# A four-layer network on eight cores: the first layer's solutions summed in banks, residuals in one operation, experts moved in the queues

## Chip, cores and metric

The kernel runs on the 8 cores of one Trainium2 chip. Each core works on its own 256 tokens of width 128 (one sequence of the batch of 8) and exchanges nothing with the others. The time is the device time of one execution in microseconds, on the slowest core. All arithmetic is float32.

## The reference, cut to what matters

```python
x = x + layernorm(delta_net(layernorm(x)))      # L0_attn: 16 value heads, 8 key heads, width 64, conv of 4 taps
x = x + layernorm(ffn(layernorm(x)))            # L0_ffn: 128 -> 64 mids x 16 inner -> 128
x = x + layernorm(attention(layernorm(x)))      # L1_attn: 16 heads of 64, causal, relative bias
x = x + layernorm(experts(layernorm(x)))        # L1_ffn: 8 experts, the best 2 mixed

# delta_net, for each token:
S = S * exp(g)
delta = (v - S^T k) * beta
S = S + k delta^T
o = S^T q                                       # then o * silu(z), a norm per head, times W_out
# layernorm(x) = (x - mean) / sqrt(var + eps), with no weights
```

## The kernel before, in words

There is one program for each engine, written out by hand, and semaphores between them; the order of the work on each engine is the order of the code. PSUM is eight banks of 512 columns. `Banks` hands them out: `begin(name, at=bank)` makes TensorE wait until the bank's last reader is done, `filled(name)` counts a product ready, `used(name)` a bank read out. Tokens lie in two groups of 128 (g = 0, 1); in the first layer they lie in four spans of 64 (C = 0 to 3), each of two chunks of 32.

**First layer.** The recurrence over tokens is turned into matrices. Inside a chunk, VectorE inverts a triangular matrix for every head in 31 rounds (two operations each, lines 1349 and 1353, counted by `T_steps`). Meanwhile TensorE multiplies for the values (`values_in(first, tap)`, line 426: four taps, spans 0 and 1, then 2 and 3), the gate `z` (line 416) and the keys; ScalarE copies the results out (`keep_v`, `keep_z`, `tail_of_keys`), GpSimd scales weights and makes decays. Then two transposes (lines 1359, 1360) turn the inverses. TensorE makes the corner between the two chunks of a span in two products of 32x32 pieces (`cross_in`, line 492; `cross_out`, line 503), for span 0, span 1, and spans 2 and 3 together. VectorE joins the corner to the 64x64 inverse (`join`, line 1374), which releases `inverse`.

Span by span then: `from_values` (inverse times values, `w{C}`), `keys_on_state` and `queries_on_state` (line 528: keys and queries with the state S), `from_state` (`ts{C}`: the inverse, scaled by GpSimd in `scale_inverse` (line 919), times the copied `ks{C}`), and on VectorE `solve_span` (line 1401), which subtracts `ts{C}` from the copy of `w{C}` and releases `solved`. The result U goes into `to_state` (`ds{C}`), which VectorE adds to the state (`carry`, lines 1391 and 1394), and into `outputs_in` (`o{C}`), with matrices BQ that GpSimd makes (lines 936 and 938) from D_rows (a transpose on VectorE, line 1383) and D_second (line 1447). `scale_queries` (line 1408) and `gate` (lines 1416 to 1423) finish a span's output; `squares`, `sum_squares`, `roots` and `scale_heads` (line 1431) are the norm per head. All products of `of_spans` (line 513) are 16 instructions of 64x64 pieces; a pair of `keys_on_state` and `queries_on_state` has 16 too. The trace counts each matmul instruction twice. At last a group is turned (`tail_turn`), multiplied by W_out (`tail_out`, `delta{g}`), normed and added to `x_res`.

**Residuals.** A layer's output goes through `add_moments` (mean and variance from PSUM, lines 112 and 114), `run_root` on ScalarE (lines 118 and 120) and `add_output`: (x - mean) * rstd to a buffer (line 125), then an addition to `x_res` (line 1442). The next norm reads `x_res`.

**Mixture of experts.** For group g: logits (line 728), maximum, exponent, `moe_ranks` (seven small steps to the gates), `moe_experts` (line 735), `moe_mix` (eight operations, lines 1571 and 1574), the transposed gates and the bias product (`moe_gates`, `moe_shift`), `moe_out` (sum, norm, residual), and the store. Group 0 is computed while attention of group 1 ends.

## Time and profile before

| what | us |
|---|---|
| median of 2 runs | 186.93 (186.14 and 187.71) |
| the profiled execution | 184.93 |
| its span on the slowest core (core 4) | 183.0 |
| spans of the other cores | 176.5 to 180.9 |
| busy on core 4: TensorE / VectorE / ScalarE / GpSimd | 137.2 / 103.9 / 88.4 / 43.6 |

The profile is of one execution; times in it count from the start of its span on one core, core 4 where nothing else is said. The span and 1.93 us around it make the execution's own time. PE is TensorE's matmul, PEld its weight load, DVE is VectorE, ACT ScalarE, POOL GpSimd. A row of the timeline gives start, length, engine, line, operation, what it writes and reads, and in brackets how long the engine had been idle and who released it.

### The profile page before, as it was taken

To read this page: it belongs to the slowest core of one execution; us is meant where nothing else is said; L and a number is where in the kernel's file an instruction comes from. 1 tells how busy PE (TensorE), PEld (TensorE's weight loads), DVE (VectorE), ACT (ScalarE), POOL (GpSimd) and SP (SyncE) were. 2 spreads that over 40 slices of the span, in tenths; PEclk is the share of its full clock that TensorE was granted. 3 is DMA by queue.
4 is the path that set the end of the run, shared out by engine and by line. 5 is a ranking of instruction groups with operands and counts; after the bars stand their busy time and mean duration, and the time that the engine had idled before them with its cause. 6 is when DMAs were issued, how large, how long until landed. Compare 5 with 4: busy or idle time off the path is not lost.

```text
span 183.0 us, 4309 instructions; the slowest of 8 cores (176.5 to 183.0 us)
## 1 busy us (share of the span) xinstructions
PE 137.2 (75%) x1714; PEld 104.0 (57%) x1714; DVE 103.9 (57%) x297; ACT 88.4 (48%) x266; POOL 43.6 (24%) x40
## 2 busy tenths in 40 slices
PE   0780939983999799967375796897999878995390
PEld 0550805421256798866275695794897668784220
DVE  4298699999931566135973117147536554763473
ACT  4347197749019412813443254729933968404201
POOL 7000689999400259900000000000000000000000
PEclk9996596996599579978858579999999999999855
DMA  3999999005400000000000000000000000000000
GB/s 92 267 315 259 345 295 297 24 0 182 166 0 4 4 4 4 4 0 4 0 0 4 0 0 2 0 4 2 0 4 0 0 0 5 0 0 14 4 0 14
DMA packets 5415, 10.59 MB, mean 58 GB/s; under 512 B 1098, under 2 KB 3732, under 8 KB 5268
## 3 DMA queue, kind: packets, MB, share of 16 engines
q1 hardware_dynamic: 5396, 10.32, 18.3%
q8 instruction: 14, 0.23, 0.5%
q14 instruction: 5, 0.04, 0.1%
HBM read 10.19 MB, written 0.13 MB: 56 GB/s over the span
## 4 chain that ended last, share of the span: by engine, by line
PE 54%; DVE 13%; ACT 12%; issue 5%; POOL 1%; DVEq 0%; POOLq 0%; ACTq 0%
PE psum L426 10%; PE psum L513 8%; PE psum L699 6%; PE psum L601 3%; PE psum L651 3%; ACT yk_yq L1159 3%; PE psum L735 3%; PE psum L717 2%; PE psum L622 2%; ACT T_tiles L1034 2%; PE psum L528 2%; PE psum L339 2%; PE psum L503 2%; PE psum L437 2%; PE psum L675 2%
## 5 line engine op out<-in xcount | busy, mean ns | idle before, releaser
L426 PE MATMUL psum<-M_tiles,xnT_pad 128*64 128x512 f32 x64 | 18.2, 707 | 3.3 <-POOL M_tiles L886 3.3
L1159 ACT ACTIVATE yk_yq<-yk_yq,least 128x128 f32<-128x128 f32 (+1 forms) x32 | 14.2, 445 | 4.7 <-DVEq L1518 4.6
L513 PE MATMUL psum<-V,D 64*64 64x64 f32 x256 | 10.9, 245 | 3.1 <-DVE Z L1416 1.7
L1512 DVE CUSTOM_DVE_ANT_0 yk_yq<-psum,BK 128x128 f32<-128x128 f32 (+1 forms) x32 | 10.2, 354 | 4.5 <-PE psum L675 2.7
L426 PEld LDWEIGHTS psum<-M_tiles,xnT_pad 128*64 128x64 f32 x64 | 4.9, 159 | 12.8 <-issue 11.8
L513 PEld LDWEIGHTS psum<-V,D 64*64 64x64 f32 x256 | 9.9, 158 | 3.5 <-DVE Z L1416 1.8
L1353 DVE TENSOR_TENSOR psum<-psum,D 128x31 f32<-128x31 f32 (+15 forms) x31 | 10.8, 349 | 1.1
L699 PEld LDWEIGHTS psum<-D,T_tiles 128*128 128x128 f32 x96 | 11.1, 192 | 0.5 <-issue 0.5
L699 PE MATMUL psum<-D,T_tiles 128*128 128x64 f32 x96 | 11.2, 274 | 0.0
L1349 DVE TENSOR_TENSOR D<-D,psum 128x31 f32<-128x31 f32 (+15 forms) x31 | 10.5, 338 | 1.1
L886 POOL TENSOR_TENSOR M_tiles<-M_tiles,wqkv 128x1024 f32<-128x1024 f32 x4 | 9.3, 2362 | 0.3 <-POOLq L880 0.3
L651 PE MATMUL psum<-xnT_pad,wqkv 128*128 128x128 f32 x64 | 8.2, 280 | 1.2 <-ACT xnT_pad L953 1.2
L686 PE MATMUL psum<-ident,yk_yq 128*128 128x128 f32 x48 | 7.0, 276 | 2.0 <-ACT yk_yq L1159 2.0
L651 PEld LDWEIGHTS psum<-xnT_pad,wqkv 128*128 128x128 f32 x64 | 7.5, 192 | 1.8 <-ACT xnT_pad L953 1.6
L919 POOL TENSOR_TENSOR chunk_tiles<-D,head 128x512 f32<-128x512 f32 x3 | 4.2, 1385 | 16.7 <-DVEq L1378 16.7
L675 PE MATMUL psum<-D 64*128 64x128 f32 x96 | 7.0, 285 | 1.1 <-DVE D L1493 1.1
L339 PE MATMUL psum<-ident,xn 128*128 128x128 f32 x6 | 2.1, 343 | 7.6 <-DVE xn L125 7.6
L1168 ACT ACTIVATE T_tiles<-psum 128x256 f32<-128x256 f32 (+1 forms) x16 | 7.2, 478 | 0.5 <-PE psum L686 0.5
L1034 ACT ACTIVATE T_tiles<-psum,tail 128x64 f32<-128x64 f32 x32 | 6.8, 365 | 1.4 <-PE psum L437 1.4
L391 PE MATMUL psum<-yk_yq 64*32 64x64 f32 x128 | 3.9, 311 | 4.8 <-ACT yk_yq L992 4.8
L675 PEld LDWEIGHTS psum<-D 64*128 64x128 f32 x96 | 5.8, 187 | 2.7 <-DVE D L1493 1.3
L1493 DVE COPY D<-psum 128x512 f32<-128x512 f32 x6 | 4.1, 690 | 5.8 <-PE psum L651 5.5
(224 smaller groups left out, 322.3 us busy)
## 6 DMA issues: line engine op xcount, KB each, us to landing
M_tiles<-in_v_taps SPq DMA_DIRECT2D x1, 2048.0 KB, 12.7
BK<-in_distance_rows SPq DMA_DIRECT2D x1, 2048.0 KB, 21.2
wqkv<-in_wv SPq DMA_DIRECT2D x1, 512.0 KB, 5.1
wz<-in_wz SPq DMA_DIRECT2D x1, 512.0 KB, 13.5
win_rep<-in_win_rep SPq DMA_DIRECT2D x1, 512.0 KB
w_out<-in_wout_rep SPq DMA_DIRECT2D x1, 512.0 KB
wout<-in_wout SPq DMA_DIRECT2D x1, 512.0 KB, 14.1
BK<-in_wp SPq DMA_DIRECT2D x1, 512.0 KB, 14.3
```

What stands on the lines that cost most here:

```text
L426: last = nc.tensor.matmul(banks.tile(f"v{C}")[side(s), :], xnT_pad[:, C * SP + tap:(C + 1) * SP + tap], by_half(wv_taps[:, tap, :], s), st ...
L513: last = nc.tensor.matmul(ps(s)[:, own(n, r)], weights(s, n, r), right[side(s), own(n, r)], start=True, stop=True)
L651: last = nc.tensor.matmul(ps[:, j * PART:(j + 1) * PART], w[:, c:c + PART], axT[g][:], start=True, stop=True)
L675: last = nc.tensor.matmul(banks.tile(f"s{g}{i}")[:, c:c + PART], qT[g][at, tile, :], kT[b][at, tile, :], start=True, stop=True)
L699: last = nc.tensor.matmul(ps[:, head(n)], PT[:, m, b * PART:(b + 1) * PART], AV[b][:].rearrange("p j n -> p (j n)")[:, head(m)], start=(b ...
L886: nc.gpsimd.tensor_tensor(wv_taps[:, tap, :], wv_taps[:, tap, :], wqkv[:, 2 * KEYS:], ALU.mult).then_inc(v_scaled, 1)
L1034: last = nc.scalar.activation(K_tail[:, C, own(n, r)], banks.tile(f"keys{i}")[:, at:at + DK], ACT.Copy, scale=tail64[:, x:x + 1])
L1159: last = nc.scalar.activation(piece, piece, ACT.Exp, scale=-1.0, bias=least[j % AHEAD][:, e:e + 1], accum_out=sums[g][:, pair(j).start + 2 ...
L1168: nc.scalar.activation(PT[:, pair(j), cols], banks.tile(f"P{g}{j}")[:] .rearrange("p (e n) -> p e n", e=2)[:, :, cols], ACT.Copy).then_inc ...
L1349: nc.vector.tensor_tensor(part, B_ch[:, r, r + 1:CH].unsqueeze(1).to_broadcast(size), T_ch[:, 0:r + 1, r].unsqueeze(2).to_broadcast(size), ...
L1353: nc.vector.tensor_tensor(below, below, part, ALU.subtract).then_inc(T_steps, 1)
L1512: last = nc.vector.tensor_tensor_reduce(probs[j % AHEAD][:, e, 0:cols], banks.tile(name)[:, e * TOKENS:e * TOKENS + cols], bias[:, pair(j) ...
```

## The change

- Solutions: `from_values` and `from_state` now add into one bank, `u{C}`. ScalarE copies the state's part with a factor of -1 (`minus_KS`) and then the whole bank to U. `solve_span` and the copies `W` are gone, and so is the semaphore `solved`.
- Order: the first value products of spans 2 and 3 stand before `head_out`, without their wait for the solve; the others wait for later rounds. Corners are made per span, with `cross_in` of one and `cross_out` of another interleaved. On VectorE, D_rows and D_second stand before the joins, and the joins are four. On GpSimd the four BQ products stand before `scale_inverse`. `outputs_in(C)` follows `from_state(C+1)`, ahead of `to_state(C+1)`, with banks of their own. The gating of spans 2 and 3 and their squares stand behind the scaling of spans 0 and 1.
- Residuals: `x_res += y * rstd` in one operation; mean * rstd is summed in a column `shift` and subtracted from `x_res` before the last addition.
- Mixture: on TensorE `moe_experts(0)`, `moe_gates(0)` and `moe_shift(0)` stand behind the attention's output of group 1; on VectorE most of group 0's mixing, `moe_out(0)` and its addition stand behind group 1's `norm_m`; on ScalarE `norm_mo` of group 0 stands behind `moe_exp(1)`.

```diff
@@ tensor @@
+                values_in(2, 0)
                 ps = begin("head_out", at=4)
...
-                pe.wait_ge(T_steps, 2 + 2 * 17)
-                values_in(2, 0)
-                pe.wait_ge(T_steps, 2 + 2 * 20)
+                pe.wait_ge(T_steps, 2 + 2 * 23)
                 values_in(2, 1)
-                pe.wait_ge(T_steps, 2 + 2 * 23)
-                values_in(2, 2)
                 key_queries()
                 pe.wait_ge(T_steps, 2 + 2 * 26)
+                values_in(2, 2)
+                pe.wait_ge(T_steps, 2 + 2 * 28)
                 values_in(2, 3)
...
+                def of_spans(ps, weights, right, first=True, last_of=True):
...
+                                                    start=first and (n, r) == OWN_ORDER[0], stop=last_of and (n, r) == OWN_ORDER[-1])
...
                 def from_state(C):
-                    ps = begin(f"ts{C}", at=2)
+                    ps = banks.tile(f"u{C}")
...
+                corners(first=0)
+                corners(first=1)
+                corners(first=2, second=0)
+                corners(first=3, second=1)
                 from_values(0, 5)
-                cross_out(2, groups[2])
+                corners(second=2)
...
+                corners(second=3)
                 from_state(1)
+                outputs_in(0)
+                to_state(1)
                 from_values(2, 7)
-                to_state(1)
-                from_values(3, 5)
                 keys_on_state(2)
                 queries_on_state(2)
                 from_state(2)
-                outputs_in(0)
+                outputs_in(1)
                 to_state(2)
-                outputs_in(1)
+                from_values(3, 5)
...
-                moe_experts(0)
                 values(1, 1)
-                moe_gates(0)
-                moe_shift(0)
                 attn_turn(1)
                 attn_out(1)
+                moe_experts(0)
+                moe_gates(0)
                 moe_norm(1)
+                moe_shift(0)
@@ scalar @@
-                    evacuate(f"ks{C}", KS)
+                    evacuate(f"ks{C}", minus_KS, scale=-1.0)
...
+                evacuate("u3", U[:, 3, :])
                 roots(0)
-                squares(2)
                 roots(1)
-                squares(3)
                 keep_turned(0)
                 keep_turned(1)
+                squares(2)
+                squares(3)
@@ vector @@
-                    norm.run_output(dve, g, delta[g][:], banks.tile(name)[:, 0:WIDTH]).then_inc(banks.used(name), 1)
+                    nc.vector.scalar_tensor_tensor(x_res[:, g, :], banks.tile(name)[:, 0:WIDTH], norm.rstd[g][:], x_res[:, g, :],
+                                                   ALU.mult, ALU.add).then_inc(banks.used(name), 1)
                     dve.wait_ge(*banks.used_at(name))
-                    nc.vector.tensor_tensor(x_res[:, g, :], x_res[:, g, :], delta[g][:], ALU.add).then_inc(res, 1)
+                    dve.sem_inc(res, 1)
...
+                        last = nc.vector.scalar_tensor_tensor(shift[g][:], norm.mv[g][:, 0:1], norm.rstd[g][:], shift[g][:],
+                                                              ALU.mult, ALU.add)
...
+                def moe_add(g):
...
+                    nc.vector.tensor_scalar(x_res[:, g, :], x_res[:, g, :], shift[g][:], None, ALU.subtract).then_inc(shifted, 1)
```

What each engine issues, at three places. First VectorE from the second transpose of the inverses (L1360 before, L1364 after) to the first addition to the state. Before:

```order
L1360 STREAM_TRANSPOSE D<-psum 128x32x32
L1374 SCALAR_TENSOR_TENSOR D<-psum,of_chunk,D 128x8x32 x2
L1383 STREAM_TRANSPOSE chunk_tiles<-chunk_tiles 128x32x32
L1374 SCALAR_TENSOR_TENSOR D<-psum,of_chunk,D 128x8x32 x2
L1391 COPY T_tiles<-psum 128x512
L1447 SCALAR_TENSOR_TENSOR T_tiles<-chunk_tiles,of_chunk,T_tiles 128x1024
L1401 TENSOR_TENSOR V<-T_tiles,psum 128x512
```

and now:

```order
L1364 STREAM_TRANSPOSE D<-psum 128x32x32
L1369 STREAM_TRANSPOSE chunk_tiles<-chunk_tiles 128x32x32
L1372 SCALAR_TENSOR_TENSOR T_tiles<-chunk_tiles,of_chunk,T_tiles 128x1024
L1383 SCALAR_TENSOR_TENSOR D<-psum,of_chunk,D 128x8x32 x3
L1397 COPY T_tiles<-psum 128x512
L1407 TENSOR_TENSOR T_tiles<-psum,head_out 128x512
L1383 SCALAR_TENSOR_TENSOR D<-psum,of_chunk,D 128x8x32
```

D_rows (L1383 before, L1369 after) and D_second (L1447, L1372) moved ahead of the joins (L1374, L1383), and the fourth join behind the first `scale_queries` (L1407).

Second, TensorE in the recurrence, from `to_state(0)` on. T_tiles as the stationary side is K_tail (`to_state`), D is the inverse or BQ, chunk_tiles the scaled inverse (`from_state`). Before:

```order
L513 MATMUL psum<-V,T_tiles 64x64 x16
L513 MATMUL psum<-V,D 64x64 x16
L528 MATMUL psum<-T_tiles,yk_yq 64x128 x16
L513 MATMUL psum<-M_tiles,chunk_tiles 64x64 x16
L513 MATMUL psum<-V,D 64x64 x16
L513 MATMUL psum<-V,T_tiles 64x64 x16
L513 MATMUL psum<-V,D 64x64 x16
L528 MATMUL psum<-T_tiles,yk_yq 64x128 x16
```

and now:

```order
L515 MATMUL psum<-V,T_tiles 64x64 x16
L515 MATMUL psum<-V,D 64x64 x16
L534 MATMUL psum<-T_tiles,yk_yq 64x128 x16
L502 MATMUL psum<-D,chunk_tiles 32x32 x16
L515 MATMUL psum<-M_tiles,chunk_tiles 64x64 x16
L515 MATMUL psum<-V,D 64x64 x16
L515 MATMUL psum<-V,T_tiles 64x64 x16
L515 MATMUL psum<-V,D 64x64 x16
L534 MATMUL psum<-T_tiles,yk_yq 64x128 x16
```

The group behind `from_state(1)` is now `outputs_in(0)`, where `from_values(2)` stood; the one behind `to_state(1)` is `from_values(2)`; and the corners of span 3 (L502) stand in between.

Third, VectorE in the mixture, from the first group's last gate step. Before:

```order
L1561 TENSOR_SCALAR gates<-chosen,row_sum 128x8
L1571 TENSOR_SCALAR mixed<-psum,gates 128x128 x2
L1574 SCALAR_TENSOR_TENSOR mixed<-psum,gates,mixed 128x128 x6
L1523 RECIPROCAL recip<-sums 128x8
L1527 TENSOR_TENSOR M_tiles<-psum,recip 128x512
L1582 TENSOR_TENSOR mixed<-mixed,psum 128x128
L1585 TENSOR_TENSOR mixed<-mixed 128x128
```

and now, from the second group's `norm_m` statistics:

```order
L1455 SCALAR_TENSOR_TENSOR shift<-n_attn_out_mv,n_attn_out_rstd,shift 128x1
L1583 TENSOR_SCALAR mixed<-psum,gates 128x128 x2
L125 TENSOR_SCALAR xn<-x_res,n_moe_mv,n_moe_rstd 128x128
L1586 SCALAR_TENSOR_TENSOR mixed<-psum,gates,mixed 128x128 x6
L1554 TENSOR_REDUCE row_max<-psum 128x1
L1555 TENSOR_SCALAR prob<-psum,row_max 128x8
L1595 TENSOR_TENSOR mixed<-mixed,psum 128x128
L1598 TENSOR_TENSOR mixed<-mixed 128x128
```

The first group's eight mixing operations and its sum have moved from ahead of the second group's attention output to behind its last norm.

## Rows read from the trace of the kernel before

**Rows 1.** The page: its head, TensorE's part 1, and the clock in 40 slices
```profile
span 183.0 us, 4309 instructions; the slowest of 8 cores (176.5 to 183.0 us)
...
PE 137.2 (75%) x1714; PEld 104.0 (57%) x1714; DVE 103.9 (57%) x297; ACT 88.4 (48%) x266; POOL 43.6 (24%) x40
...
PEclk9996596996599579978858579999999999999855
```

**Rows 2.** Windows of core 4 (busy by engine, clock, DMA share, GB/s)
```profile
58.00:66.00 8.00, 6.86 (x215) 6.50 (x208) 3.93 (x5) 3.67 (x8) 1.58 (x2) 0.61 0.02 4
```

**Rows 3.** Windows of core 1, the same stretch
```profile
58.00:66.00 8.00, 7.46 (x238) 6.93 (x234) 6.23 (x7) 2.02 (x5) 6.08 (x5) 1.00 0.02 6
```

**Rows 4.** Timeline, the end of the solve and the start of the recurrence
```profile
44.13 0.42 PE L470 MATMUL psum<-head,ident 64*64 64x32 f32 x4 [3.61 <-ACT Z L1023]
...
50.14 1.95 DVE L1360 STREAM_TRANSPOSE D<-psum 128x1024 f32<-128x1024 f32 x1
...
54.28 1.94 PE L426 MATMUL psum<-M_tiles,xnT_pad 128*64 128x512 f32 x8
...
58.82 0.48 DVE L1374 SCALAR_TENSOR_TENSOR D<-psum,of_chunk,D 128x256 f32<-128x256 f32 x1 [6.73 <-PE psum L503]
...
60.60 1.97 PE L513 MATMUL psum<-V,D 64*64 64x64 f32 x32
```

**Rows 5.** Timeline, VectorE and GpSimd operations on SBUF
```profile
23.68 1.22 DVE L1339 TENSOR_TENSOR D<-D,chunk_tiles 128x1024 f32<-128x1024 f32 x1
...
61.34 2.08 DVE L1383 STREAM_TRANSPOSE chunk_tiles<-chunk_tiles 128x1024 f32<-128x1024 f32 x1
...
67.19 1.06 POOL L925 TENSOR_TENSOR M_tiles<-T_tiles,span_decay 128x512 f32<-128x512 f32 x1 [0.66 <-DVEq L1396]
...
67.28 2.05 DVE L1447 SCALAR_TENSOR_TENSOR T_tiles<-chunk_tiles,of_chunk,T_tiles 128x1024 f32<-128x1024 f32 x1 [0.22 <-DVE T_tiles L1391]
...
68.21 2.04 POOL L919 TENSOR_TENSOR chunk_tiles<-D,head 128x512 f32<-128x512 f32 x1
```

**Rows 6.** Timeline, the recurrence, the end of the layer, a copy with a factor
```profile
69.13 1.15 PE L513 MATMUL psum<-M_tiles,chunk_tiles 64*64 64x64 f32 x32 [0.28 <-ACT M_tiles L953]
...
73.28 1.59 PE L528 MATMUL psum<-T_tiles,yk_yq 64*64 64x128 f32 x32
...
75.15 0.97 PE L513 MATMUL psum<-M_tiles,chunk_tiles 64*64 64x64 f32 x26 [0.28 <-ACT M_tiles L953]
...
79.32 0.69 DVE L1416 TENSOR_TENSOR Z<-psum,Z 128x512 f32<-128x512 f32 x1 [0.21 <-DVE T_tiles L1394]
...
91.00 1.29 DVE L1431 TENSOR_TENSOR Z<-Z,rms 128x512 f32<-128x512 f32 x2
...
134.27 0.60 ACT L953 ACTIVATE D<-psum 128x512 f32<-128x512 f32 x1 [1.40 <-PE psum L651]
```

**Rows 7.** Timeline, the first residual
```profile
97.89 0.30 DVE L112 BATCH_NORM_STATS2 n_delta_stats<-psum 128x6 f32<-128x128 f32 x1 [1.79 <-PE psum L601]
...
99.08 0.41 DVE L125 TENSOR_SCALAR delta<-psum,n_delta_mv,n_delta_rstd 128x128 f32<-128x128 f32 x1 [0.67 <-ACT n_delta_rstd L120]
99.52 0.29 DVE L1442 TENSOR_TENSOR x_res<-x_res,delta 128x128 f32<-128x128 f32 x1
```

**Rows 8.** Timeline, the mixture of experts
```profile
159.06 3.68 PE L699 MATMUL psum<-D,T_tiles 128*128 128x64 f32 x32
...
160.76 1.13 DVE L1574 SCALAR_TENSOR_TENSOR mixed<-psum,gates,mixed 128x128 f32<-128x128 f32 x4 [0.21 <-DVE mixed L1574]
...
165.62 1.07 ACT L953 ACTIVATE M_tiles<-psum 128x512 f32<-128x512 f32 x2
...
168.34 0.30 DVE L112 BATCH_NORM_STATS2 n_attn_out_stats<-psum 128x6 f32<-128x128 f32 x1 [1.85 <-PE psum L717]
...
171.48 0.35 DVE L125 TENSOR_SCALAR xn<-x_res,n_moe_mv,n_moe_rstd 128x128 f32<-128x128 f32 x1 [0.67 <-ACT n_moe_rstd L120]
```

**Rows 9.** Window of the last norm to the last addition, as rows 2
```profile
171.48:181.08 9.60, 5.80 (x11) 2.34 (x11) 6.08 (x24) 1.25 (x5) 0.00 (x0) 0.55 0.01 2
```

More of the change, by code:

```diff
@@ L211, in sandwich @@
         delta = [sb(f"delta{g}", [PART, WIDTH]) for g in range(2)]
+        shift = [sb(f"shift{g}", [PART, 1]) for g in range(2)]
         fxn = axn = mxn = [xn[:, g, :] for g in range(2)]
@@ L481, in _ @@
                 values_in(2, 3)
-                def cross_in(i, spans):
-                    ps = begin(f"cross_in{i}", at=(5, 6, 7)[i])
-                    for C in spans:
-                        for x, (r, n) in enumerate((r, n) for r in range(REP) for n in range(KT)):
-                            at = ((C - spans[0]) * OWN_HEADS + x) * CH
-                            for s in range(SIDES):
-                                last = nc.tensor.matmul(ps[quad(2 * s + 1), at:at + CH], kk_cross[quad(2 * s), lane(r, n, C), :],
-                                                        T_rows[quad(2 * s), lane(r, n, C), :], start=True, stop=True)
-                    last.then_inc(banks.filled(f"cross_in{i}"), 1)
@@ L508, in of_spans, with corners @@
-                def of_spans(ps, weights, right):
+                def corners(first=None, second=None):
+                    if first is not None:
+                        ps_in = begin(f"cross_in{first}", at=(5, 6, 7, 0)[first])
+                    if second is not None:
+                        ps_out = begin(f"cross_out{second}", at=(4, 2, 3, 1)[second])
+                        pe.wait_ge(T_turned, 2)
+                        pe.wait_ge(*banks.used_at(f"cross_in{second}"))
+                    for x, (r, n) in enumerate((r, n) for r in range(REP) for n in range(KT)):
+                        at = slice(x * CH, (x + 1) * CH)
+                        for s in range(SIDES):
+                            upper, lower = quad(2 * s), quad(2 * s + 1)
+                            if first is not None:
+                                last_in = nc.tensor.matmul(ps_in[lower, at], kk_cross[upper, lane(r, n, first), :],
+                                                           T_rows[upper, lane(r, n, first), :], start=True, stop=True)
+                            if second is not None:
+                                last_out = nc.tensor.matmul(ps_out[upper, at], Z_cross[lower, second, at],
+                                                            TT[lower, lane(r, n, second), :], start=True, stop=True)
+                    if first is not None:
+                        last_in.then_inc(banks.filled(f"cross_in{first}"), 1)
+                    if second is not None:
+                        last_out.then_inc(banks.filled(f"cross_out{second}"), 1)
@@ L523, in on_state @@
+                    if C == 0:
+                        last.then_inc(banks.filled(f"u{C}"), 1)
                 def on_state(name, C, at, keys, out):
@@ L938, in _ @@
                     nc.gpsimd.tensor_tensor(BQ[:, at, CH:SP], kq_kept[:, :, CH:SP], D_second[:, at, :], ALU.mult).then_inc(queries, 1)
+                for C in (1, 2):
+                    scale_inverse(C)
+                keep_state(1)
+                scale_inverse(3)
                 keep_state(2)
@@ L1059, in _, with keep_cross @@
                 keep_v(3)
-                def keep_cross(i, first, last):
-                    evacuate(f"cross_in{i}", Z_cross[:, first:last].rearrange("p C n -> p (C n)"), (last - first) * OWN_HEADS * CH)
+                def keep_cross(C):
+                    evacuate(f"cross_in{C}", Z_cross[:, C, :], OWN_HEADS * CH)
                 def spread_inverse(first, last):
@@ L1245, in _ @@
                 keep(1, 7)
-                moe_gates(0)
-                norm_mo.run_root(act, 0)
                 attn_turn(1, 0)
@@ L1362, in _, with join @@
                 dve.sem_inc(T_turned, 1)
[L1364 to L1376 removed]
+                dve.wait_ge(q_conv, TAPS - 1)
+                nc.vector.transpose(blocks_turned(D_rows), D_ch[:].rearrange("p j i -> p i j")).then_inc(D_turned, 1)
+                dve.wait_ge(D_turned, 1)
+                dve.wait_ge(crossed_keys, 1)
+                nc.vector.scalar_tensor_tensor(D_second, D_rows, of_chunk[:, 1:2], D_cross, ALU.mult, ALU.add).then_inc(D_turned, 1)
+                def join(C):
+                    name = f"cross_out{C}"
+                    dve.wait_ge(*banks.filled_at(name))
+                    dve.wait_ge(halves, (2, 4, 6, 6)[C])
+                    right = by_span(T64, C, C + 1)[:, 0, :, CH:SP]
+                    ps = banks.tile(name)[:, 0:OWN_HEADS * CH]
+                    nc.vector.scalar_tensor_tensor(right, ps.rearrange("p (x i) -> p x i", i=CH), of_chunk[:, 2:3], right,
+                                                   ALU.mult, ALU.add).then_inc(banks.used(name), 1)
                     dve.wait_ge(*banks.used_at(name))
                     dve.sem_inc(inverse, 1)
[L1380 to L1384 removed]
+                join(0)
+                join(1)
+                join(2)
                 def carry(C):
```

182 lines of the change are left out of this document (77 added, 105 removed).

## The prediction, made before the changed kernel ran

> **What bounds the kernel now.** I read the page's first part, then the windows, then the timeline of the slowest core (core 4) piece by piece, since an average over stages says little here. TensorE is the busiest engine, 137.2 of 183.0 us, yet it is not full, and its granted clock falls several times in the first 110 us and in the last 15 [rows 1]: every layer norm, every step of the recurrence and the end of the mixture stage is a chain in which one engine waits for another. The reader should see three things. Two cores in the same stretch run at different clocks: from 58 to 66 us core 4 was granted 0.61 of full speed, most of it at the lower level, 1.2 GHz [rows 2], core 1 1.00, that is 2.4 GHz [rows 3]. The eight spans, 176.5 to 183.0 us, differ mostly by such spells, and the slowest core is the time. Second, after the triangular solve on VectorE (second transpose from 50.14 us, 1.95 long) TensorE is still busy with products for the values, held up by a wait of 3.61 us at 44.13; the first piece of the inverse is joined only at 58.82 [rows 4]. Third, in every step of the recurrence TensorE stands still for ScalarE's copy of the state's part (0.28 us before the group at 69.13) [rows 6], then for VectorE's subtraction.
>
> **The start of the first layer.** The first of the last four groups of value products no longer stands behind ScalarE's copy of z2 and no longer waits for the solve, so the 3.61 us of waiting is used. On TensorE I get: `head_out` at about 42.3, then the wait for 23 rounds of the solve, about 43.3, then three value groups of 1.94 and the key-query products at twice 1.04 (below), so about 51.2, against 56.2 before [rows 4]. The 32x32 corner products follow, 64 in, 64 out, some 3.3 us, to 54.5. But VectorE now does the transpose of `D_rows` (2.08) and `D_second` before the first join. The second is the place where a row needs reading: L1447 took 2.05 us, beside a GpSimd operation on SBUF (L925) that had started 0.09 us earlier and took 1.06; GpSimd's next, L919 of the same size, took 2.04 and ended 0.92 us after L1447 [rows 5]. So the two engines took turns. An operation on two SBUF tensors of the same size that ran with little beside it, L1339, took 1.22. Now both engines are released by the same transpose; VectorE needs no signal from another engine and should start first, so I take 1.22, and GpSimd's product (1.3 us, an estimate from 1.06) comes after. Bounds: 1.22 and, with GpSimd first, 2.5. The join (0.48) then ends at 50.14+1.95+2.08+1.22+0.48 and gaps = 56.0 us, against 59.3: **-3.3**. What hid the two operations before was VectorE's waiting in the recurrence; that cover is gone, but without them the join would come only about 2 us earlier.
>
> The Trainium skill, SBUF — State Buffer, "Who interferes with whom", says that VectorE operations with two SBUF inputs and GpSimd operations that read SBUF exclude each other for the whole instruction, the one that starts first winning. By that rule the trace agrees (2.04 instead of 1.06), and if GpSimd wins, the join ends 1.3 us later, as in the rival below.
>
> **The recurrence.** Removed: the copies of w1, w2 and w3 (0.60 each, as the row at 134.27), VectorE's three subtractions (0.69) with the round trip between PSUM, ScalarE and VectorE. Added: ScalarE copies the summed bank once per span (0.60), and the state's copy changes its sign, which I cost at nothing, since a bank's copy with a factor, the attention's queries at 134.27, took 0.60 too [rows 6]. The wait "solution ready" is now on that copy; behind it on TensorE stands the next `to_state`, and one output product is placed in front to fill it. Paces at full clock: a group of 16 instructions per 1.04 us (four from 69.13 to 73.28), a pair of products with the state 1.59 us and 1.87 from its start to the product on the copied result (73.28 to 75.15) [rows 6]. From the join to the first solution copied is 2.1 us. Then 13 groups (3 from values, 3 from the state, 3 to it, 4 outputs), 13 x 1.04 = 13.5; pairs 1.87 + 1.87, and 2.2 for the first, which has corners behind it: 5.9. So the last output ends 21.5 us after the join, at 77.5. I find no other wait in it: bank of output 2 is freed by the gating of span 0, at about 66.5, needed at 75.7. GpSimd does four products (5.1 us) first and `scale_inverse` from about 60.5; it is needed at 62.5.
>
> The end of the layer is then VectorE's. The scaling of span 0 needs its root, which stands on ScalarE behind the last solution's copy: about 21.0 us after the join. Behind it come 2 scalings (1.29), 4 gating operations of 0.69, 2 sums (estimated like the scalings, 1.3), the small bias row (an estimate of 0.3), 2 scalings (1.29) [rows 6], with gaps 7.0 us: so the norm of `delta0`, which VectorE takes only after all four spans, starts 28.0 us after the join, at 84.0; TensorE has the product ready at about 83. "First spans finished first" is thus only half used: group 1's scaling is ahead of group 0's norm in VectorE's queue.
>
> **The clock.** TensorE has nothing to do from about 54.5 to 56.1. Core 4 had a shorter gap at this step, between the corners and the join at 58.82, and then ran at the lower level, core 1 did not [rows 2, 3]. I take one such spell. Its price: 16 instructions take 1.97 instead of 1.15 us [rows 4, 6]; three and a half groups are on the path in it, with part of it under the copy: 2.4. So `delta0` at 86.4 against 97.89 [rows 7]: **-11.5**. Bounds of the spell: 0, and 5 for two.
>
> **The residuals.** From L125 (99.08) through L1442 (99.52) to the next at 99.85 is 0.77 us [rows 7]. One operation takes 0.34 to 0.41 plus a gap of 0.03, so 0.33 to 0.40 goes; I take 0.35. The small shift operation lies under ScalarE's roots (0.67 of waiting for VectorE), and the final subtraction too. On the path are `delta0`, `delta1`, ffn1 and attn0: **-1.4**. The other two lie beside the experts or are counted below. Bounds -0.7 and -1.6.
>
> **The end.** TensorE does the values of group 1 before the experts: they start 1.6 us earlier than 159.06. ScalarE's copies of the turned output no longer wait behind `norm_mo` (165.62), so the product starts at about 163.2 instead of behind the first of these two copies, and the norm at 165.3 instead of 168.34; with the one-operation residual, and two mixing operations squeezed in before it, `xn` comes at 168.25 instead of 171.48 [rows 8]: -3.2. But group 0's rest now stands in VectorE's queue behind that point: 6 mixing operations (4 took 1.13, so 1.75), 4 of `moe_out(0)` and 3 of `moe_add(0)`, each like the 0.29 to 0.41 of the residual [rows 7], 1.2 and 1.0: 3.95 us. From 171.48 to its last addition VectorE was busy 6.08 of 9.60 us [rows 9]; of the 3.52 idle, 0.67 for the root stays and some 0.65 are gaps of 0.03 between operations, and the other 2.2 (waits for logits, exponent, experts, bias) I let be filled. Given back: 1.7. Together **-1.5**. Bounds -3.0 and 0.
>
> **Sum.** Core 4: -11.5-1.4-1.5 = -14.4, from the profiled execution's 184.93 (span 183.0 plus 1.93) to 170.5. That execution is 2.0 below the median of the two runs, 186.93, so a median of about 172.5; on the cores that had fewer spells before, less is gained, but they started up to 6.5 us lower [rows 1], and one of them will be the slowest, for which I add 0.5: **173.0 us**.
>
> **The rivals.**
> - Full clock throughout (A). TensorE is denser than before, and core 1 kept 2.4 GHz at this step [rows 3]. Against it: the new gap is longer, and one core of eight is enough. -2.4: 170.6 us.
> - A second spell and GpSimd first (B). Core 4 fell twice between 55 and 85 us in the old kernel [rows 1], and which engine wins the turn is a race of about 0.1 us. +1.3+2.4: 176.7 us.
> - The gain is a tenth of what I add up (C): the recurrence keeps waiting once per step, because the copy of the summed bank (1.2 us from first product to copy, 0.6 long) is later than the one group placed before `to_state`, and GpSimd's `scale_inverse`, now behind 5.1 us of products, is late as well. Three steps of 2 us, the GpSimd product 2, and a norm behind VectorE 2: 183 us, no change that is measurable. The paces above speak against it.
> - Slower (D). TensorE stays at 1.2 GHz from 43 us to the last output. Price: 14 groups at +0.82 = 11.5, three pairs at +1.3 = 3.9 (their rate by the same ratio of 1.97 to 1.15), corners 1.1, less 2.4 counted: 14.1; three value groups (+1.7 each) and the key-query products (+1.8), less 1.4 of slack: 5.5. 192.6 us. It decides from about 14 of these 19.6 us, that is when over two thirds of the stretch run at the lower level; core 4's row of clocks has it for under half of its stretch [rows 1], and TensorE now idles less.
> - That the change does not do what it says: group 0 is not ahead in VectorE's queue. This is already in the sum.
>
> **How the numbers follow.** Forecast 0.50, A 0.18, B 0.24, C 0.05, D 0.03. Within 2% of 186.93, about what a measurement of this kernel can tell from no change, means 183.2 to 190.7. Faster: forecast, A and B, 0.92; same 0.05; slower 0.03. Range: A with its lower bounds, 168.5, to B with the upper bounds of the end and the residuals, 179.5.
>
> **What would show it.** Right: the first join ends near 56 us, `D_second` takes about 1.2 and not 2.05 us, groups of the recurrence follow without waits over 0.5 us, `delta0`'s norm starts 28 us after the join (30.4 with a spell) and right behind `scale_heads`, the second `xn` of the mixture stage near 11 us before the end. Wrong: TensorE late with the corners, waits before `to_state` or `from_state`, ScalarE late with the roots, or TensorE ending last at the end where I have VectorE.

## The result and the profile after

The changed kernel takes 171.21 us, the median of 11 runs (lowest 170.28), against 185.95 us, the median of 10 runs of the kernel before beside them. The ratio is 0.918, with a 95% interval of 0.914 to 0.922: faster by 8.2%. Forecast were 173.0 us, 168.5 to 179.5. The profiled execution took 170.53 us, with a span of 168.6 us. One execution of the changed kernel (186.80 us), and one each of two kernels below (corners split, 184.42, and GpSimd adds, 185.28), stand in the medians but not in the ratios or in the counts of spans: in them all four cores of one die had a mean clock of 0.75 to 0.80 and spans of 174.9 to 184.7 us.

The page of the changed kernel, against [rows 1]: its head, the engines' busy time, TensorE's clock in 40 slices, and the first line of the chain that ended last.

```profile
span 168.6 us, 4313 instructions; the slowest of 8 cores (166.8 to 168.6 us)
...
PE 126.8 (75%) x1714; PEld 96.7 (57%) x1714; DVE 99.6 (59%) x296; ACT 88.3 (52%) x267; POOL 43.7 (26%) x40
...
PEclk9998579999699759999998799999999999999985
...
PE 46%; DVE 32%; ACT 12%; issue 6%; DMA 1%; DVEq 0%; ACTq 0%
```

TensorE has the same 1714 products and is busy 10 us less; its mean granted clock on core 4 rose from 0.859 to 0.922, so more of them ran at full clock. The spans of the cores now lie within 1.8 us; before, within 6.5.

The timeline of core 4 from the solve to the recurrence, against [rows 4] and, for the two operations on SBUF, [rows 5].

```profile
43.30 3.60 PE L427 MATMUL psum<-M_tiles,xnT_pad 128*64 128x512 f32 x8 [2.33 <-DVE psum L1357]
...
52.17 2.06 DVE L1369 STREAM_TRANSPOSE chunk_tiles<-chunk_tiles 128x1024 f32<-128x1024 f32 x1
54.27 1.29 DVE L1372 SCALAR_TENSOR_TENSOR T_tiles<-chunk_tiles,of_chunk,T_tiles 128x1024 f32<-128x1024 f32 x1
55.47 0.48 DVE L1383 SCALAR_TENSOR_TENSOR D<-psum,of_chunk,D 128x256 f32<-128x256 f32 x1
...
54.38 2.30 POOL L937 TENSOR_TENSOR D<-T_tiles,chunk_tiles 128x512 f32<-128x512 f32 x1 [6.61 <-DVE chunk_tiles L1369]
...
57.20 0.26 PE L502 MATMUL psum<-D,chunk_tiles 32*32 32x32 f32 x2 [2.06 <-issue]
57.40 1.97 PE L515 MATMUL psum<-V,D 64*64 64x64 f32 x32
```

Three things are to be seen. The first join ends at 55.95 (55.47 and 0.48). `D_second` started 0.11 us ahead of GpSimd's product and took 1.29; the product took 2.30. (All eight cores show that order, 0.10 to 0.11 us apart.) And the first product on the inverse starts at 57.40, 1.45 behind the join that should release it: ahead of it in TensorE's queue the last pair of corner products waits 2.06 us for nothing that the profile shows. The kernel before had the same in small, behind a join that ended at 59.30, and I had read over it:

```profile
60.41 0.25 PE L503 MATMUL psum<-D,chunk_tiles 32*32 32x32 f32 x1 [1.14 <-issue]
```

The same core at the layer's end (VectorE), against [rows 7].

```profile
85.51 1.29 DVE L1430 TENSOR_TENSOR Z<-Z,rms 128x512 f32<-128x512 f32 x2
86.72 0.29 DVE L112 BATCH_NORM_STATS2 n_delta_stats<-psum 128x6 f32<-128x128 f32 x1
...
87.90 0.35 DVE L1441 SCALAR_TENSOR_TENSOR x_res<-psum,n_delta_rstd,x_res 128x128 f32<-128x128 f32 x1 [0.67 <-ACT n_delta_rstd L120]
88.39 0.29 DVE L112 BATCH_NORM_STATS2 n_ffn_stats<-x_res 128x6 f32<-128x128 f32 x1
```

And the end of the kernel, against [rows 8, 9].

```profile
152.33 0.30 DVE L112 BATCH_NORM_STATS2 n_attn_out_stats<-psum 128x6 f32<-128x128 f32 x1 [3.15 <-PE psum L722]
...
155.20 0.35 DVE L125 TENSOR_SCALAR xn<-x_res,n_moe_mv,n_moe_rstd 128x128 f32<-128x128 f32 x1
...
166.31 0.29 DVE L1610 TENSOR_TENSOR x_res<-x_res,delta 128x128 f32<-128x128 f32 x1
```

The norms of the attention's output and of `delta` end a stage each, so the first statistics row of each makes a milestone. All in us; the columns are differences between start times (the join: its end; the last column: to the end of the last addition).

| core 4 | join ends | to delta0 | to delta1 | to attn0 | to attn1 | to second xn | to last addition |
|---|---|---|---|---|---|---|---|
| before | 59.30 | 38.59 | 10.75 | 38.85 | 20.85 | 3.14 | 9.60 |
| changed | 55.95 | 30.77 | 9.46 | 38.70 | 17.45 | 2.87 | 11.40 |
| difference | -3.35 | -7.82 | -1.29 | -0.15 | -3.40 | -0.27 | +1.80 |

The sum is -14.5, the span's change -14.4. Not all of it is the edit: core 4 was the core with the most low clock before. From the join to delta0 the quickest cores took 35.70 us (core 0) before and 28.40 (core 3) after, 7.3 less; and from delta0 to delta1, where core 4 gained 1.29, seven cores took 9.48 to 9.75 before, and two of the changed kernel's cores took 10.5.

### The profile page after: what moved, and what is told of

The parts are those of the page before. It is cut to its first block, busy times and chain, and to the rows that moved or that the text cites. A ratio compares the mean times of both kernels' runs of the same rounds, so it can differ in the third digit from the quotient of the medians.

```text
span 168.6 us, 4313 instructions; the slowest of 8 cores (166.8 to 168.6 us)
## 1 busy us (share of the span) xinstructions
PE 126.8 (75%) x1714; PEld 96.7 (57%) x1714; DVE 99.6 (59%) x296; ACT 88.3 (52%) x267; POOL 43.7 (26%) x40
## 4 chain that ended last, share of the span: by engine, by line
PE 46%; DVE 32%; ACT 12%; issue 6%; DMA 1%; DVEq 0%; ACTq 0%
PE psum L515 9%; PE psum L704 6%; DVE psum L1357 5%; DVE D L1353 5%; PE psum L427 4%; PE psum L656 4%; ACT yk_yq L1163 3%; DVE yk_yq L1289 3%; PE psum L722 2%; PE psum L639 2%; PE psum L534 2%; PE psum L627 2%; DVE mixed L1586 2%; DVE yk_yq L1524 2%; PE psum L680 2%
## 5 line engine op out<-in xcount | busy, mean ns | idle before, releaser
L427 PE MATMUL psum<-M_tiles,xnT_pad 128*64 128x512 f32 x64 | 16.8, 656 | 5.6 <-POOL M_tiles L891 3.2
L704 PE MATMUL psum<-D,T_tiles 128*128 128x64 f32 x96 | 11.2, 274 | 0.0
L1353 DVE TENSOR_TENSOR D<-D,psum 128x31 f32<-128x31 f32 (+15 forms) x31 | 10.5, 338 | 1.1
L958 ACT ACTIVATE M_tiles<-psum 128x512 f32<-128x512 f32 x7 | 4.0, 592 | 11.3 <-PE psum L534 7.6
L691 PEld LDWEIGHTS psum<-ident,yk_yq 128*128 128x128 f32 x48 | 5.4, 143 | 3.3 <-issue 3.2
L1143 ACT ACTIVATE T_tiles<-psum,ffn_shift,ffn_cols 128x128 f32<-128x128 f32 x16 | 6.0, 464 | 2.1 <-PE psum L627 2.1
```

The source lines that it names most:

```text
L427: last = nc.tensor.matmul(banks.tile(f"v{C}")[side(s), :], xnT_pad[:, C * SP + tap:(C + 1) * SP + tap], by_half(wv_taps[:, tap, :], s), st ...
L691: last = nc.tensor.transpose(ps[:, e * TOKENS + b * PART:e * TOKENS + (b + 1) * PART], probs[j % AHEAD][:, e, c], ident[:])
L704: last = nc.tensor.matmul(ps[:, head(n)], PT[:, m, b * PART:(b + 1) * PART], AV[b][:].rearrange("p j n -> p (j n)")[:, head(m)], start=(b ...
L1353: nc.vector.tensor_tensor(part, B_ch[:, r, r + 1:CH].unsqueeze(1).to_broadcast(size), T_ch[:, 0:r + 1, r].unsqueeze(2).to_broadcast(size), ...
```

## The experiments

Twelve kernels were run, each beside the kernel before. The first three take the change apart; the fourth is a first test of the value products.

**Residuals alone.** The kernel before, with the changed `add_output`, `add_shift` and the final subtraction:

```diff
-                    norm.run_output(dve, g, delta[g][:], banks.tile(name)[:, 0:WIDTH]).then_inc(banks.used(name), 1)
+                    nc.vector.scalar_tensor_tensor(x_res[:, g, :], banks.tile(name)[:, 0:WIDTH], norm.rstd[g][:], x_res[:, g, :],
+                                                   ALU.mult, ALU.add).then_inc(banks.used(name), 1)
```

> The kernel before with only the one-operation residuals (and their shift operations). Prediction's sum: 1.4 us less than before (0.35 at delta0, delta1, ffn1, attn0), so about 184.5 against 186. By the profile of the changed kernel, where xn of the first norm came 0.28 us sooner behind its residual instead of 0.35: 1.1 less. Rival: the second group's residuals stand beside other work, and only two of the four count: 0.6 less.

Measured: 189.57 against 186.55 us, a ratio of 1.018 with an interval of 1.004 to 1.032: no gain, and whether it is slower by 2% is unclear. Neither expectation had that. By milestones the edit itself gains: on cores at full clock 0.3 from delta1 to attn0 (38.83 to 38.51), 0.01 from attn0 to attn1 (20.84), 0.27 to the second `xn`. But three of the profile's eight cores took 25.5 us from attn0 to attn1 instead of 20.84, with low clock right behind a pause of TensorE in the attention (before: one core, 23.9); below this is called the fall. Two more took 22.3 and 22.4, with low clock only near the end of the stretch. The windows of one of the three (core 7: length, busy by engine, clock, DMA share, GB/s):

```profile
138.00:140.00 2.00, 1.77 (x20) 1.44 (x16) 1.49 (x9) 1.63 (x7) 0.00 (x0) 1.00 0.00 0
140.00:162.00 22.00, 20.05 (x130) 17.36 (x128) 9.75 (x45) 13.00 (x43) 0.00 (x0) 0.77 0.00 1
```

**The end alone.** The kernel before, with the new order of the mixture stage on three engines:

```diff
-                moe_experts(0)
                 values(1, 1)
-                moe_gates(0)
-                moe_shift(0)
                 attn_turn(1)
                 attn_out(1)
+                moe_experts(0)
+                moe_gates(0)
...
```

> The kernel before with only the new order of the mixture stage (values, turn and output of group 1 ahead of the experts of group 0; group 0's mixing behind the norm of group 1). Prediction's sum: the second xn of that stage 3.2 us sooner, 1.7 given back on VectorE: 1.5 us less than before. Rival: VectorE, which holds all of what was moved, gives back everything: 0 to 0.5 less.

Measured: 189.42 us, in runs from 186.22 to 194.69, too scattered for a verdict; in its profile core 0 took 25.8 us from attn0 to attn1, the same fall. The other seven took 17.5 instead of 20.86 (-3.36), and 11.06 instead of 9.2 to 9.74 from `xn` to the last addition. So the milestones confirm both halves of the term: -3.4 and about +1.4 (another 0.34 is the shift's subtraction, which comes with the residuals).

**The first layer alone.** The changed kernel with residuals and mixture as before.

> The changed kernel with residuals and mixture stage as before, that is the first layer's part alone. Prediction's sum: 11.5 us less than before, so about 174.5. Rival (the three parts need each other, or the last two are worth more than their terms): 10 or less. If the three parts alone add up to what the changed kernel gains (about 15), they are independent.

Measured: 175.23 against 186.55 us, 0.939 (0.927 to 0.951): 11.3 us less, forecast 11.5. So the first layer's part is shown to carry most of the gain. No run parts the summed banks from the new order inside it. The changed kernel's further 4 us are 2.3 in the median core span (170.0 to 167.7), and the rest the slowest core: three of this kernel's eight profiled cores took 23.9 us from attn0 to attn1.

**Values earlier.**

```diff
-                pe.wait_ge(T_steps, 2 + 2 * 23)
+                pe.wait_ge(T_steps, 2 + 2 * 17)
                 values_in(2, 1)
```

> The changed kernel, but the second of the last four groups of value products waits for round 17 of the solve, not 23. In the changed kernel TensorE stood 2.33 us there, the group behind it ran at the lower clock, and the corner products began at 52.4 on core 4. They ended in a pause of 2.06 us before the last pair of corners, released by nothing the profile shows, and the first product on the inverse came at 57.40 though its join had ended at 55.95; on the cores that began the corners early (core 3: 50.4) it came 0.15 to 0.2 us behind the join. Theory: the pause is TensorE waiting for its own instructions, a fixed 2.3 to 2.7 us behind an instruction packet that the corners trigger; with corners 1.5 to 2 us earlier it lies under the join, and the product starts at 56.1 to 56.3: 1.2 us less than the changed kernel on its slowest core. Rival: the pause follows the join (released by it), so nothing changes: 0. Second rival: a longer wait before the corners lets the clock fall more: 0.5 to 1 more.

Measured: on seven cores the corners began at 50.3 to 50.4 and the first product on the inverse at 56.03 to 56.25 (core 6: 51.3 and 57.05), 0.16 behind the join (0.24 on core 4), where the changed kernel's slowest core had 57.40; the 1.2 us are there. Two executions took 170.01 and 170.23 us, 0.3 to 1.2 below the changed kernel's medians. But four took 179.35 to 179.93, for a median of 179.49: one or two of the eight cores fell in the attention. Core 0 (span 177.9 us), then core 1 (166.7) of the same execution:

```profile
138.00:140.00 2.00, 1.49 (x8) 1.24 (x9) 1.03 (x5) 1.22 (x6) 0.00 (x0) 0.84 0.00 0
140.00:162.00 22.00, 22.00 (x100) 20.84 (x100) 4.46 (x18) 6.14 (x17) 0.00 (x0) 0.50 0.00 0
```

```profile
138.00:140.00 2.00, 2.00 (x20) 2.00 (x20) 1.08 (x6) 1.60 (x6) 0.00 (x0) 1.00 0.01 4
140.00:162.00 22.00, 15.72 (x102) 11.56 (x101) 12.97 (x52) 6.88 (x22) 0.00 (x0) 0.96 0.01 3
```

Core 0 is busy 22.00 of 22.00 us and stays at 1.2 GHz. The fall costs 10 us, two thirds of what the whole change brought. On both cores TensorE had stood about 1.4 us just before (from 136.98 and 135.50), for ScalarE's exponents.

The next four kernels ask whether that fall is chance, and put prices on three steps.

**The changed kernel again.** No edit.

> The changed kernel itself, again. In its first 12 executions no core of an undisturbed die was above 169.7 us. In the kernel whose value products came earlier 6 of 48 core spans were 178 us: TensorE fell to 1.2 GHz behind its 1.4 us pause between the two groups of the attention and stayed there for over 20 us. Theory: that fall is a matter of small shifts in time that the edit brought, and the changed kernel stays free of it: all spans 166 to 170, about 171.2 us. Rival: it is a matter of the chip or of chance, and appears here too: some spans near 178, a time near 180 in some executions.

Measured: 170.52 us, all 48 spans 166.2 to 169.2. The theory held: with the other 11 executions of the changed kernel, no span near 178 in 136.

**The norm of delta0 ahead.**

```diff
-                scale_heads(2)
-                scale_heads(3)
...
                 add_moments(norm_delta, 0, "delta0")
+                scale_heads(2)
+                scale_heads(3)
```

> The changed kernel with the norm of delta0 ahead of the scaling of spans 2 and 3 in VectorE's queue. The prediction called the change half used because group 0's norm stands behind these two operations (1.29 us). tail_out(0) ends at 84.9 on core 4, the norm began at 86.72 right behind them. Theory: the norm begins at about 85.4, group 0's chain to its FFN is 1.2 us shorter, and since TensorE waits for it (2.46 us before the transposes at 89.98) the whole gains 0.5 to 1.2 us. Rival: group 1's turn (TensorE waited 1.39 us for the scaling at 86.26) comes 0.5 us later and delta1 sets the pace: 0, or up to 0.5 more.

Measured: three executions 170.65 to 171.09 us, three near 180 (4 of 48 spans near 178), on the same chip where the changed kernel, run again beside it, had none. The rival held. Counted from the start of `scale_heads(0)` on core 4, the norm of delta0 begins 5.65 instead of 6.86 us later, `xn` 9.46 instead of 9.72 (it then waits for its root, 1.10 instead of 0.57), and delta1 16.37 instead of 16.32. "First spans only half used" was a true reading without a price.

**Corners split.**

```diff
-                corners(first=3, second=1)
+                corners(first=3)
                 from_values(0, 5)
+                corners(second=1)
```

> The changed kernel with the second half of the last interleaved corner products behind the first product on the inverse, so that 64 fewer instructions of TensorE (32 weight loads, 32 products) stand before that product. Theory (TensorE waits for its own instructions): the pause comes after the same number of instructions, so it now falls behind the first product on the inverse has begun, or within it; the first of its products starts 0.1 to 0.3 us behind the join (56.1 to 56.3) on every core, but the group is interrupted. Total: within 0.7 us of the changed kernel. Rival (the pause belongs to the last pair of corners, or to whatever stands before a product that waits): it stays as it is, directly before the first product on the inverse, and this comes at 57.2 to 57.4 on the late cores.

Measured: on all eight cores the first product now starts 0.15 to 0.16 us behind the join, also on core 6, whose join ended late, at 56.65. Core 6, then core 1:

```profile
56.17 0.48 DVE L1384 SCALAR_TENSOR_TENSOR D<-psum,of_chunk,D 128x256 f32<-128x256 f32 x1
...
56.80 1.97 PE L515 MATMUL psum<-V,D 64*64 64x64 f32 x32 [2.54 <-issue]
```

```profile
56.25 1.64 PE L515 MATMUL psum<-V,D 64*64 64x64 f32 x32 [1.30 <-issue]
```

The pause in front of the pair is gone, so it does not belong to a product that waits for the join. Nor was the group interrupted, as the theory had it. On cores 1, 4 and 5 it even started only 0.9, 1.5 and 1.2 us behind the instruction packet (below), so TensorE does not stand still for a fixed time behind one; but the corner products behind the group start 2.5 to 2.7 us behind the packet there, with the group's 16 products in between. That fits a pause which comes after a number of instructions, and was over when that number was reached. In all, 171.84 us, 0.6 to 1.3 slower than the changed kernel, since the second join now waits for corners behind that group (59.26 on core 0; 56.26 in the changed kernel).

What the pause follows in time is the trace's instruction queue. In the changed kernel's profile, core 4, this one packet of 0.02 MB lies in the window from 54.58 to 54.72:

```profile
q8 instruction: 1, 0.02, 52.6%
```

The pair starts at 57.20, 2.6 us later. On the other seven cores packets at 52.7 to 54.7 are followed by the pair 2.2 to 2.7 us later; in the kernel before, over eight cores, the same 2.2 to 2.7. The joins end anywhere from 1.3 us before the pair to 0.7 us behind it. That TensorE waits there for its own instructions is inferred from this; no run changed the fetching alone. The Trainium skill, Runtime: NRT & Kernel Launch, "Instruction fetch mechanics", says that instructions are refilled in blocks of 16 KiB, 256 of them, and that crossing a block is mostly hidden. The packet's size agrees; here, behind corner products that start 0.01 to 0.02 us apart, two instructions each, the crossing shows as 2.06 us.

**GpSimd adds.** Group 0's shift, norm output and last addition on GpSimd:

```diff
-                moe_add(0)
...
+                nc.gpsimd.tensor_scalar(x_res[:, 0, :], x_res[:, 0, :], shift[0][:], None, ALU.subtract).then_inc(added0, 1)
...
+                nc.gpsimd.tensor_scalar(delta[0][:], mixed[0][0][:], norm_mo.mv[0][:, 0:1], norm_mo.rstd[0][:], ALU.subtract, ALU.mult
+                                        ).then_inc(added0, 1)
...
+                nc.gpsimd.tensor_tensor(x_res[:, 0, :], x_res[:, 0, :], delta[0][:], ALU.add).then_inc(added0, 1)
```

> The changed kernel with the last three operations of group 0 (its shift, the norm's output and the addition to the residual) on GpSimd, which is idle there, instead of between VectorE's rank and mixing of group 1. Theory: VectorE sets the end (busy almost without a gap for the last 11.4 us), so what leaves it (0.29+0.35+0.29, with gaps 0.9 us) goes off the time: 0.9 less. Rival: TensorE's expert products or ScalarE's exponent are late next, or GpSimd's reading of SBUF takes turns with VectorE's additions: 0.3 less or nothing.

Measured: from `xn` to the last addition 10.57 instead of 11.41 us on every core (-0.84, expected -0.9): VectorE sets the end. But from there to the end of the span it is 2.3 to 2.4 instead of 2.0, for a reason I did not find. 170.30 us against 170.52, median core 167.1 against 167.4: 0.2 to 0.3 of the 0.9 are seen in the time, within the scatter.

The next three are on the pause ahead of the fall.

**Pause filled.** Values earlier, and:

```diff
                 finish(1, 4)
+                finish(1, 5)
                 add_moments(norm_ao, 0, "attn0")
                 add_output(norm_ao, 0, "attn0", res_attn)
-                finish(1, 5)
```

> The kernel with the value products earlier, and in the attention VectorE takes the scores of pair 5 of group 1 before the norm of attn0 instead of behind its residual. There TensorE stands 1.38 us for ScalarE's exponents of that pair (ScalarE waits 1.09 us for VectorE), and it is directly behind this pause that single cores fell to 1.2 GHz for over 20 us (6 of 48 core spans near 178 us with the value products earlier, 4 of 48 with the norm ahead, 0 of 136 of undisturbed dies in the changed kernel). Theory: the pause is what lets the clock fall; with some 1.1 us of it gone no core falls, all spans stay below 170, and from the norm of attn0 to that of attn1 it takes 16.4 to 17.0 us instead of 17.45: 169 to 170 us. Rival: the fall has another cause (chance, heat, the dense stretch behind), so about one span in eight stays near 178 and the time of most executions near 180; the clean spans may still be shorter.

Measured: 168.94 us (168.28 to 169.06), no span above 167.0, and 16.23 to 16.25 us from attn0 to attn1 on every core of the profile. TensorE's wait there went from 1.38 us (changed kernel, core 4) to 0.17. The changed kernel, then this one:

```profile
138.78 0.63 PE L691 MATMUL psum<-ident,yk_yq 128*128 128x128 f32 x4 [1.38 <-ACT yk_yq L1163]
```

```profile
137.13 0.63 PE L691 MATMUL psum<-ident,yk_yq 128*128 128x128 f32 x4 [0.17 <-ACT yk_yq L1163]
```

**Best guess.** The same with GpSimd's additions.

> The same, with group 0's last three operations on GpSimd as well. If the gains add: 0.84 us (measured from the last xn to the last addition, 11.41 to 10.57) less 0.35 that the store of the output was then longer, so 0.4 to 0.5 below the one before. Rival: no difference, as the slowest core is set by the clock.

Measured: 168.19 us (167.90 to 168.31), 0.906 of before (0.902 to 0.909): 0.75 less than the last, where 0.4 to 0.5 was expected, and below both kernels of the comparison.

**Residuals filled.** The kernel before, one-operation residuals, `finish(1, 5)` moved.

> The kernel before with the one-operation residuals alone, and the same early scores. With the residuals alone it ran 3 us slower than before, and in its profile three of eight cores took 25.5 us from the norm of attn0 to that of attn1 instead of 20.84. Theory: this loss is the fall behind the pause; without the pause all cores take 20.8 or less there, and the kernel is 1 to 2 us faster than before: 184 to 185. Rival: the loss has another cause: it stays at 188 to 190.

Measured: 184.64 against 185.73 us (0.996, 0.992 to 1.000), where the residuals alone had 189.57. No core took more than 21.6 us from attn0 to attn1, so the 25.5 were gone. But the theory's "20.8 or less on all cores" was missed: two took 19.64, six 21.1 to 21.6, with low clock later in the stretch. Core 7, window as above:

```profile
155.00:163.00 8.00, 6.82 (x29) 5.85 (x28) 2.86 (x10) 1.88 (x6) 0.00 (x0) 0.57 0.03 8
```

Nor did the two run side by side: the residuals alone ran on chip 12, this kernel on chip 1, where the kernel before too had a milder clock (no core's mean below 0.851, against 0.839 to 0.840 for its lowest on chips 12, 6 and 13). That the fall behind the pause was that kernel's loss is likely, not shown.

**Join between.** Best guess, with the first join between `D_rows` and `D_second`.

```diff
+                join(0)
                 dve.wait_ge(D_turned, 1)
                 dve.wait_ge(crossed_keys, 1)
                 nc.vector.scalar_tensor_tensor(D_second, D_rows, of_chunk[:, 1:2], D_cross, ALU.mult, ALU.add).then_inc(D_turned, 1)
...
-                join(0)
                 join(1)
```

> The best guess with the first join between VectorE's transpose of D_rows and D_second, instead of behind both. The prediction held that VectorE's operations set the first product on the inverse: with the join 1.2 us sooner (ends near 54.8 instead of 55.95) the recurrence would start 1.2 us sooner and the whole take up to 1.2 us less. Theory after the last runs: TensorE, in order, has its last pair of corner products in front of it, and they wait for its own instructions until 2.3 to 2.7 us behind an instruction packet, 55.9 on core 4. So the first product stays at 55.9 to 56.1, and the time within 0.3 us of the best guess, 168.2. In neither case may D_second in 1.29 us change, GpSimd's product beside it neither.

Measured: 168.76 us, 0.907 of before (0.900 to 0.914), by that ratio the same as the best guess, though 0.57 above it where 0.3 was allowed (the two ran on different chips). On core 4 the join ends 1.47 us sooner, the first product starts 0.44 sooner (56.18 to 55.74; expected 55.9 to 56.1), directly behind the pair of corners. On cores 2, 5 and 7 it starts 1.3 to 1.9 us behind the join, with 2.0 to 2.4 us of idle time ahead of that pair. Core 4:

```profile
54.13 0.43 DVE L1388 SCALAR_TENSOR_TENSOR D<-psum,of_chunk,D 128x256 f32<-128x256 f32 x1
54.77 1.93 DVE L1396 SCALAR_TENSOR_TENSOR T_tiles<-chunk_tiles,of_chunk,T_tiles 128x1024 f32<-128x1024 f32 x1 [0.21 <-DVE D L1388]
...
54.36 1.26 POOL L937 TENSOR_TENSOR D<-T_tiles,chunk_tiles 128x512 f32<-128x512 f32 x1 [6.62 <-DVE chunk_tiles L1377]
...
55.55 0.26 PE L502 MATMUL psum<-D,chunk_tiles 32*32 32x32 f32 x2 [1.44 <-issue]
55.74 1.97 PE L515 MATMUL psum<-V,D 64*64 64x64 f32 x32
```

The expectation's last sentence was wrong: GpSimd now started first (54.36 against 54.77), took 1.26, and `D_second` took 1.93, and so on all eight cores. By the rule of the Trainium skill that the prediction drew on (SBUF — State Buffer, "Who interferes with whom"), that is the order turned round; the trace agrees.

## Why the prediction was right, and where it was not

The forecast for the profiled core was 170.5 us and it took 170.53. That close an agreement is luck. To delta0 the core gained 11.2 of the forecast 11.5; the four residual steps gave about 0.4 of 1.4; a gain of clock of about 1.0, which stands in no term, made up for that; and the end gave 1.9 for 1.5.

- **The start (-3.3).** Measured -3.35, by the chain named: `D_second` 1.29 for 1.22, VectorE first. Missed: TensorE was to go on at 56.1 and went on at 57.40. It had waited 2.33 us for the solve, its next group took 3.60 at the lower clock, the corners began at 52.4 instead of 51.2, and the wait for instructions came on top. The prediction priced the two moved operations by the join, about 2 us. For one of them that was tried: without `D_second` ahead, the join came 1.47 sooner and the recurrence began 0.44 sooner, as TensorE's own queue is next.
- **The recurrence (delta0 at 86.4 with one spell).** Measured 86.72, 30.77 us behind the join for 30.4, although 1.3 of it is the missed pause; so the chain itself was 0.9 shorter than worked out. The step "wait for bank and copy hidden by one group" held: idle of 0.28 us twice, before `from_state`. The norm stood behind `scale_heads`, as forecast, but that cost nothing.
- **The clock.** One spell after the gap came, clock 0.64 on core 4 from 58 to 66 us. It came on all eight cores (0.64 to 0.91), also on core 1, 0.66, where [rows 3] had none: the longer gap takes something back. Not in the sum: delta0 to delta1, -1.29, of which 0.3 is the residual and most of the rest the clock (other cores of before needed 9.5 to 9.7 there, core 4 10.75).
- **The residuals (-1.4).** This term was mis-sized. At `delta0` 0.49 for 0.77 us: -0.28 for -0.35: behind the 0.35 of the operation the next statistics start only 0.14 later, where the program waits for a semaphore that VectorE itself counts up. Delta1 and ffn1, forecast -0.7, gave 0.15 in the changed kernel and 0.32 alone; attn0, forecast -0.35, gave 0.01, as TensorE sets that stretch.
- **The end (-1.5).** Measured -3.40 and -0.27, +1.80: -1.9. `xn` comes 3.67 sooner for 3.2, 1.8 is given back for 1.7, and VectorE is the bound, which GpSimd's additions show (10.57 for 11.41).
- **From the profile to the median (+2.5).** Measured 0.7. The forecast's miss of 1.8 us is this term: 2.0 was taken from two runs of before, whose cores spread over 6.5 us in the profile; those of the changed kernel spread over 1.8.

Rival A's full clock did not come, B's second spell and GpSimd first neither, nor C's waits or D's low clock throughout. Two sums of the prediction do not come out. C's 183 us are a gain of 3.9, more than a quarter of the forecast one and not a tenth, and lie just outside its own band of no change (183.2 to 190.7). And A and B with the bounds named for the range give 168.9 and about 179, not 168.5 and 179.5. Neither changes a verdict at 171.21.

What none of my cases had is the fall in the attention. It is shown that it costs 10 us on a core. It was seen with two edits to the changed kernel that lie 50 us and more ahead of it (6 of 48 spans, 4 of 48, against none of 136), and not with two others (corners split and GpSimd adds, none of 80). With the 1.4 us pause gone it was not seen in 144 spans of three kernels. But the falls were seen on chips 12 and 6 and the kernels without the pause ran on chips 1 and 13, so that it was the pause and not the chip is likely and not shown. What spares the changed kernel, which has the pause, stays open.

## What to carry to other kernels

Low clock behind a pause of 1.4 us ahead of a dense stretch of TensorE cost 10 us on one core of eight here, and it hides in a comparison as "the edit is slower"; look at each core's span between milestones before an edit is judged by its time. Behind the small products of this kernel TensorE seems to have used up its instructions faster than they came (1.3 to 2.1 us of idle time): look for idle time with the releaser "issue" there, and put nothing urgent next in that queue. A saved operation counts only in stretches that its own engine sets.

## What the runs showed of the hardware

- TensorE, busy 22.00 of 22.00 us on core 0 of "values earlier", stayed at 1.2 GHz the whole time. The Trainium skill, TensorE: Matmul & The Clock Gate, Part 1, says that activity releases the throttle; in this stretch it did not.
- After 32x32 products TensorE waited (0.6 to 1.1 us in the kernel before, 1.3 to 2.1 in the changed one) until 2.2 to 2.7 us behind an instruction packet, on all eight cores of both.
- Of two operations on SBUF, VectorE's and GpSimd's, the one that started first kept its time (1.29 or 1.26) and the other was stretched (2.30 or 1.93), on all eight cores of both kernels.
